# Router logits in four parts between the shared expert's matmuls, in place of one block

## The diff under test

The function that makes the logits gets a part number, 0 to 3. A part is two sequences, four products. Part 0 keeps the waits, and part 3 keeps the signal to VectorE. Parts 0 and 1 go ahead of the two groups of the second layer of unit 0, and parts 2 and 3 ahead of the two groups of the first layer of unit 3, which follows at once. The number of products, their operands and their bank stay.

```diff
@@ -94,6 +94,7 @@
 LOGITS_BANK, RANK_BANK, TOKEN_BANK = 2, 3, 2
 ROW_BANKS = (2, 3)
 SHARED_LAG, FETCHED_EARLY = 2, 2
+LOGIT_PARTS = 4
 REST = (B * RW + KD * T + PICKS * B * P // 2 + 8 * B * E + 2 * KD * T + 2 * HIDDEN_SLOTS * TQ
         - (W_SLOTS - FIRST_W) * WP - (X_SLOTS - FIRST_X) * RW - (Y_SLOTS - FIRST_Y) * D + 32)
 ROUTE_CONSTS = 16
@@ -1674,15 +1675,17 @@
             turn_x3(0)
             project_heads(B - 1)
 
-            def logits():
-                for k in range(KD):
-                    job_copied(pe, ("xn3T", k, 1))
-                pe.wait_ge(moew_in, MOEW)
-                for b in range(B):
+            def logits(part):
+                if part == 0:
+                    for k in range(KD):
+                        job_copied(pe, ("xn3T", k, 1))
+                    pe.wait_ge(moew_in, MOEW)
+                for b in range(part * B // LOGIT_PARTS, (part + 1) * B // LOGIT_PARTS):
                     for k in range(KD):
                         mm = nc.tensor.matmul(ps[0:L, LOGITS_BANK, b * E:(b + 1) * E], xn3T[:, k, b * L:(b + 1) * L],
                                               wg_sb[:, k, :], start=(k == 0), stop=(k == KD - 1))
-                mm.then_inc(logits_ready, 1)
+                if part == LOGIT_PARTS - 1:
+                    mm.then_inc(logits_ready, 1)
 
             def ranks():
 
@@ -1728,6 +1731,8 @@
 
                     pe.wait_ge(silu_done, u - 1)
                 for k in range(KD):
+                    if u == LOGITS_AT + 1:
+                        logits(LOGIT_PARTS // 2 + k)
                     at = W1_AT + k * F + ft * P
                     mm = three(ps[:, u % 2, 0:TQ], [part[:, at:at + P] for part in shared_part],
                                [part[:, k, chunk(q)] for part in xn3_part], k == 0, k == KD - 1)
@@ -1737,6 +1742,8 @@
                 q, ft = divmod(u, FT)
                 pe.wait_ge(hidden_split, u + 1)
                 for m in range(KD):
+                    if u == LOGITS_AT - SHARED_LAG:
+                        logits(m)
                     at = W2_AT + ft * D + m * P
                     mm = three(ps[:, 4 + 2 * q + m, 0:TQ], [part[:, at:at + P] for part in shared_part],
                                [part[:] for part in hidden_part[u % HIDDEN_SLOTS]], ft == 0, False)
@@ -1747,8 +1754,6 @@
                 shared_first(u)
                 if u == SECOND_HALF_AT:
                     turn_x3(1)
-                if u == LOGITS_AT:
-                    logits()
                 if u == RANKS_AT:
                     ranks()
                 if u == INVERT_AT:
```

## The computation

```python
# T = 800 tokens, h = 256, E = 8 experts, F = 1024, TOP_K = 2
logits = x @ Wg
probs = jax.nn.softmax(logits, axis=-1)
vals, idx = jax.lax.top_k(probs, TOP_K)
weights = vals / (jnp.sum(vals, axis=-1, keepdims=True) + EPS)
cw = jnp.zeros((T, E)).at[jnp.arange(T)[:, None], idx].set(weights)
y = jnp.einsum('tef,efh->teh', silu(jnp.einsum('th,ehf->tef', x, W1) + b1), W2) + b2
out = jnp.einsum('te,teh->th', cw, y)
shared = silu(x @ Ws1 + bs1) @ Ws2 + bs2
out = out + 0.1 * shared
```

## Where the time went without the edit

| what | value |
|---|---|
| time, median of 3 runs (lowest, highest) | 1041.1 us (1037.24, 1043.16) |
| profiled execution | 1040.73 us, span 1039.0 us |
| TensorE busy, whole span | 866.4 us (83%) |
| VectorE busy | 879.6 us (85%) |
| ScalarE busy | 817.6 us (79%) |
| GpSimd busy | 678.0 us (65%) |
| DMA, mean over the span | 120 GB/s |

### One profiled run, no edit

The page is one execution under the profiler, slowest core; times in us unless marked ns, Lnnn a source line. Parts: engine busy times, 40 slices in busy tenths (PEclk is TensorE's granted clock), DMA queues, the critical chain, the costliest instruction groups (busy, mean ns, idle before and its releaser), DMA issues.

```text
span 1039.0 us, 19633 instructions
## 1 busy us (share of the span) xinstructions
PE 866.4 (83%) x7068; PEld 721.9 (69%) x7068; DVE 879.6 (85%) x1082; ACT 817.6 (79%) x1804; POOL 678.0 (65%) x432
## 2 busy tenths in 40 slices
PE   5997776867877878778787899888888899999995
PEld 3544665766767767667776566667777679999995
DVE  6899999999999999999999998857777764566663
ACT  3899999999999999999999892356667654677773
POOL 2001999999999999999999994574211016344422
PEclk9987799999999999999999899979999979999998
DMA  6001334444544443333444441430000008999963
GB/s 202 9 8 40 104 111 112 111 112 111 113 112 112 111 112 112 112 112 112 112 111 112 105 111 32 143 111 16 16 16 2 2 2 274 371 359 361 362 176 57
DMA packets 88184, 124.24 MB, mean 120 GB/s; under 512 B 11243, under 2 KB 81128, under 8 KB 88072
## 3 DMA queue, kind: packets, MB, share of 16 engines
q1 hardware_dynamic: 83976, 116.83, 38.5%
q0 software_dynamic: 4112, 6.16, 3.0%
HBM read 116.73 MB, written 7.86 MB: 120 GB/s over the span
## 4 chain that ended last, share of the span: by engine, by line
PE 39%; DVE 31%; issue 14%; ACT 10%; DMA 3%; DVEq 0%; POOLq 0%; POOL 0%; ACTq 0%
DVE states L2009 20%; PE ps L1291 11%; DVE states L1987 5%; PE ps L1796 5%; PE ps L1274 4%; PE ps L1433 3%; PE ps L1427 3%; PE ps L1583 3%; DMA sums<-y_tile,token_of 2%; PE ps L1379 2%; PE ps L1570 2%; ACT xT L1062 2%; PE ps L1599 1%; ACT probs L1157 1%; PE ps L1284 1%
## 5 line engine op out<-in xcount | busy, mean ns | idle before, releaser
L773 POOL TENSOR_TENSOR states<-states,c_row 128x800 f32<-128x800 f32 x255 | 475.0, 1965 | 86.6 <-DVE states L2009 86.6
L1427 PE MATMUL ps<-ident,states 128*100 128x128 f32 x1792 | 229.0, 276 | 7.1 <-ACT wdt_or_y L1045 7.1
L2009 DVE TENSOR_TENSOR_SCAN states<-sb_decay,ps 128x800 f32<-128x800 f32 x128 | 233.0, 1820 | 1.8 <-ACT sb_decay L1070 1.1
L2009 DVE TENSOR_TENSOR_SCAN states<-ps,states 128x800 f32<-128x800 f32 x128 | 231.6, 1809 | 1.1 <-ACT ps L1070 1.1
L1062 ACT ACTIVATE xT<-xn_tok,xT 100x256 f32<-100x256 f32 x512 | 216.6, 494 | 1.5 <-PE ps L1379 1.4
L1427 PEld LDWEIGHTS ps<-ident,states 128*100 128x100 f32 x1792 | 201.0, 130 | 13.9 <-ACT wdt_or_y L1045 8.3
L1379 PE MATMUL ps<-ident,xT 100*128 100x100 f32 x1024 | 117.7, 260 | 105.4 <-DVE states L2009 100.0
L1379 PEld LDWEIGHTS ps<-ident,xT 100*128 100x128 f32 x1024 | 98.3, 147 | 139.4 <-issue 116.0
L1070 ACT ACTIVATE ps<-dt,neg_a 128x396 f32<-128x396 f32 x256 | 141.2, 583 | 33.3 <-DVE states L2009 32.3
L1070 ACT ACTIVATE sb_decay<-dt,neg_a 128x396 f32<-128x396 f32 x256 | 144.7, 613 | 4.9 <-DVE states L2009 4.9
L1157 ACT ACTIVATE probs<-ps,neg_max 100x361 f32<-100x361 f32 x128 | 70.8, 561 | 43.5 <-DVE neg_max L2141 43.5
(11 more groups left out here) (280 smaller groups left out, 1652.4 us busy)
## 6 DMA issues: line engine op xcount, KB each, us to landing
c_row<-rows SPq DMA_DIRECT2D x256, 200.0 KB, 3.1
w_tile<-in_w SPq DMA_DIRECT2D x40, 1024.0 KB, 12.2
b_row<-rows SPq DMA_DIRECT2D x32, 200.0 KB, 3.1
ctx<-in_ctxT SPq DMA_DIRECT2D x8, 361.0 KB, 3.7
win<-in_winT SPq DMA_DIRECT2D x2, 1024.0 KB, 10.7
shared_raw<-in_w SPq DMA_DIRECT2D x2, 1024.0 KB, 6.0
wout<-in_woutT SPq DMA_DIRECT2D x2, 512.0 KB, 6.3
side_sums<-blank_rows SPq DMA_DIRECT2D x8, 128.0 KB
```

Of the source, the lines that this page charges most:

```text
L773: nc.gpsimd.tensor_tensor(st, st, c_row[i % C_SLOTS][:].unsqueeze(1).broadcast_to([P, CP, TQ]), ALU.mult).then_inc(product_ready, 1)
L1427: mm = nc.tensor.matmul(y_at(b, j), states[i % RING][:, at:at + L], ident[:], start=(n == 0 and b % 2 == 0 and j == 0), stop=(n == N - 1), ...
L2009: nc.vector.tensor_tensor_scan(st, rates, inflows, 0.0, ALU.mult, ALU.add).then_inc(scan_done, 1)
```

## On the chip

The edit hardly moved the run time (+0.37%).

The changed kernel takes 1044.65 us (median of 21 runs, 1040.51 to 1048.80) against 1041.1 us for the kernel before (21 runs, 1036.41 to 1046.43). The medians are 3.6 us apart; the ratio of the two sets of runs is 1.0037 with a 95% interval of 1.0024 to 1.0051, about 3.9 us slower, where 1.8 us less were forecast. The time lies outside the range of 1036.6 to 1042.5 us. The profiled execution took 1046.31 us, its span 1044.6 us. This pair of profiles differs by more (5.6 us) than the medians do.

What follows compares the result with a forecast made beforehand. It took TensorE alone to set the pace from the second shared-expert unit on: 2.60 us back from the clock, less a 0.8 us wait, gives 1.8 us off 1041.1 us. It predicted 1039.3 us, range 1036.6 to 1042.5 us.

Steps and rivals of the forecast that it cites:

- TensorE alone sets the pace here: From the second shared-expert unit on, the chain of waits stays on TensorE's matmuls, so a microsecond saved there should reach the end.
- the logits are complete 1.6 us later and the picking ends 1.6 us later: Logits end nine matmuls later, 9 x 0.18 = 1.6 us, so VectorE's routing ends 1.6 us later.
- the sum: Net forecast over logits, clock and ranks: 2.60 us back less 0.8 us wait, 1.8 us off 1041.1 us.
- the steps behind the ranks move along: Steps behind the rank products follow the ranks and shift with them; no separate size given.
- the clock would more likely than not stay up: With three full matmuls (about 0.55 us) between logit parts of 0.81 us, TensorE's clock somewhat more likely than not stays up.
- The 2.60 us: 36 shared-expert matmuls behind the logit block take 9.28 us, 36 later ones 6.68 us; a clock staying up returns the difference.
- The wait ahead of the ranks, estimated at 0.8 us: TensorE would reach the rank products at 858.05 us, their input may come as late as 859.6 us; estimated loss 0.8 us.

## Afterwards

### Why the prediction was wrong

**That TensorE alone sets the pace here, so that what it saves reaches the end.** In this stage that was true of the trace before, but only as long as VectorE's picking of the experts has slack. Before, the experts were picked 9.27 us after the start of shared-expert unit 2, and TensorE wanted them at 13.89 us: 4.6 us of slack. The change used up more than that.

**That the logits are complete 1.6 us later and the picking ends 1.6 us later.** This is the step that failed. The logits were complete 7.94 us after the start of unit 2 in place of 4.65 us, 3.3 us later: nine more matmuls stand ahead of their end, some of these and the last two parts at the low clock, and 0.3 us is a wait for GpSimd that the block used to cover. And the picking took 7.47 us in place of 4.62 us, which the sum had not thought of. With half of the parts inside unit 3's first layer, that layer is complete as soon as the logits are. ScalarE then begins unit 3's SiLU 1.3 us behind the softmax's exponential (3.4 us before), and GpSimd's subtractions fall on the second half of the picking, where operations of 0.23 us take up to 1.11 us. Together the experts were picked 6.1 us later (15.41 in place of 9.27 us). With GpSimd held until the experts are picked, the picking took 4.63 us again. The Trainium skill, on the page "SBUF — State Buffer", section "Who interferes with whom", says that a VectorE instruction with two inputs in SBUF contends with a GpSimd instruction that reads SBUF, for ports that are locked exclusively, and that a reduction never contends. The trace agrees: the element-wise operations took 0.72 to 1.11 us, the reduction between them 0.22 us.

**The main cause.** The logits come late, so the picking of the experts, which had run beside TensorE, now stands in the chain of waits that ends last. With the logits in one block but late as well, behind the first layer of unit 3, the kernel took 1044.62 us, a ratio of 1.0038 (1.0019 to 1.0057) to the kernel before, as with the four parts (1.0037): lateness alone is enough for the whole loss. Whether parts would cost something without lateness is open. With two parts, both inside the second layer of unit 0, nothing waited for the picking, and the ratio was still 1.0022 (1.0001 to 1.0043); but the clock fell in the second part, and the row store still went out 4 us later than before. The lateness reaches the end by two roads. First, TensorE waits for the picked experts, 0.9 us in the changed kernel's profile and 2.5 us in two others whose clock was up, and in these two the clock fell behind the wait. The expert tiles start 49.2 to 50.7 us after unit 2 in these three, against 45.9 to 47.5 us in four traces with the old order. With the ranks asked for one unit later, the wait was 0.4 us, the clock stayed up and the tiles started at 46.1 us. That shows the road up to the tiles; the ratio of 1.0012 (0.9993 to 1.0031), with a median still 2.3 us above that of the kernel before, does not show how much of the end it is. Second, the row store and the expert weights wait for the same picking. With these transfers alone held back and TensorE's order untouched, the kernel had a ratio of 1.0029 (1.0007 to 1.0051) for the rows and 1.0021 (1.0003 to 1.0039) for the weights.

**That the steps behind the ranks move along.** They do not move rigidly. The tail behind the expert tiles has two lengths, near 145 and near 149 us; in the traces with the merge ahead of tile 14 the longer one goes with a merge of the two sums of scatter-adds that is issued later than about 106.3 us after the tiles' start. In the profiles the kernel before had the short one and the changed kernel the long one. How often each kernel falls on either side can't be read from single profiles, so the split of the 3.9 us between TensorE (1.8 us in this pair of profiles, up to 3.8 us in another pair) and the tail stays open.

**That the clock would more likely than not stay up.** This held. In four of the five traces with four parts the clock stayed at 1.00 through the parts; in the five with one block it fell behind the block. In the changed kernel's own profile it fell in the third part. The 2.60 us were read from one execution: in two of the four traces with the old order the low stretch was shorter, and TensorE reached the ranks 1.5 us sooner than in the profile before. And what the clock gave was not used: in the two traces with the clock up and a wait of 2.5 us, TensorE reached the ranks about 11.4 us after the start of unit 2 (13.96 less the wait of 2.53), 2.5 us sooner than before, and spent that time waiting.

**The wait ahead of the ranks, estimated at 0.8 us.** The 0.9 us of the profile come out close to it by accident: with the clock fallen, TensorE was late at the ranks as well. With the clock up, the case that the sum was made for, the wait was 2.5 us. The estimate also started from VectorE's last operation before its idle time, which ended at 857.98 us; the ranks need only `both_bits`, which ended at 856.03 us. With the 1.6 us of delay that the prediction allowed, that is 857.6 us, ahead of TensorE at 858.05 us: by its own numbers there was no wait, and the wait came from the delay being 6.1 us.

### What to carry to other kernels

When work is spread out to keep an engine busy, look first at who waits for its last piece: a delay of it is free only up to the slack of that consumer, here 4.6 us. Count not only the delay but also what the consumer's work will now run beside, since an operation that comes to run beside another engine's can take three to five times as long (0.72 to 1.11 us in place of 0.23 us here). At the end of this kernel, a serial chain with an engine's issue in it goes with 4 us more for a shift of a few tenths of a microsecond; look for such levels before reading small differences between single profiles.

### What the runs showed of the hardware that was not expected

- A scatter-add whose issue on GpSimd began more than 0.04 us into VectorE's 2.28 us subtraction (two inputs in SBUF) ended 1.4 to 1.5 us after the subtraction. In the changed kernel that made issues of 3.11 and 3.61 us, where 1.6 us are the rule. The Trainium skill, on the page "SBUF — State Buffer", section "Who interferes with whom", infers that such an element-wise operation leaves the building of descriptors alone; the trace has an indirect transfer delayed beside one, and the measurement decides here. Which part of the issue waits is not shown.
- TensorE's clock stayed at its upper level through 32 records of 8 columns where three 400-column matmuls (0.65 us) stood between groups of eight (0.63 us), in four of five traces; without them, it fell in five of five, and with two groups of sixteen it fell in the second, in the one trace of that kind. It also fell right behind a wait of 2.5 us followed by the small rank products, in both traces that had one of that length; behind a wait of 1.5 us, in the one trace with the late block, it stayed up.
